# A new order of loads and first products, and the low parts of q and k on GpSimd

### What does this kernel compute?

```python
xn = layernorm(x)                                   # x: 8 x 256 x 512
q, k, v = xn @ wq.T, xn @ wk.T, xn @ wv.T           # 32 heads of q, 8 of k and v, 128 wide
q, k = rope(q), rope(k)
s = q @ k.T / sqrt(128)                             # each k head serves 4 q heads
s = where(row >= 107, s * key_scale, s) + causal    # key_scale 0.5, 1.5 or 1 by column
s = softmax(s) @ v @ wo.T
mid = einsum('tf,erf->ter', xn, A)                  # 4 experts of rank 16, the best 2 by xn @ router_w.T
delta = einsum('te,teo->to', gates, einsum('ter,eor->teo', mid, B) * 4)
out = x + s * silu(delta)
```

### What does the change do?

The loads come in a new order: w_k and w_q of the first units stand ahead of w_v, and the tables of the rotation, with the k columns first, are loaded in two parts. Identity and causal mask are no longer loaded: GpSimd makes them with `affine_select`. TensorE projects k first, pass by pass, then q(0), then v. The products of v are in two groups with q(1) between them, and k(1) follows scores(0). The subtractions that give the low parts of q and k go from VectorE to GpSimd, and several splits of the opening change their engine or place. The parts of the experts' B are waited for at the split of B alone.

```diff
--- before.py
+++ after.py
@@ -49,7 +49,7 @@
 MASKED = -1e38
 
 
-T_COSQ, T_SINQ, T_COSK, T_SINK, T_RATIO = 0, 256, 512, 768, 1024
+T_COSK, T_SINK, T_COSQ, T_SINQ, T_RATIO = 0, 256, 512, 768, 1024
 T_COLS = T_RATIO + P
 
 RAW, RING = 3, 2
...
@@ -245,19 +244,21 @@
 
             for t in range(TILES):
                 sp.dma_start(x_sb[:, t, :], x[P * t:P * (t + 1), :]).then_inc(x_in[t], 16)
-            sp.dma_start(ident[:, :], identity).then_inc(ident_in, 16)
-            for what, u in (("v", 0), ("k", 0), ("q", 0)):
-                load(what, u)
-            sp.dma_start(causal_sb[:, :], causal).then_inc(causal_in, 16)
-            sp.dma_start(tab[:, :], tables).then_inc(tables_in, 16)
-            for what, u in (("q", 1), ("k", 1)):
+            load("k", 0)
+            load("q", 0)
+            sp.dma_start(tab[:, 0:T_COSQ], tables[:, 0:T_COSQ]).then_inc(k_table_in, 16)
+            load("q", 1)
+            sp.dma_start(tab[:, T_COSQ:], tables[:, T_COSQ:]).then_inc(tables_in, 16)
+            load("v", 0)
+            for what, u in (("k", 1), ("q", 2)):
                 load(what, u)
             sp.dma_start(ar[:, :, :], a_r.rearrange("p (c r) -> p c r", c=DC)).then_inc(experts_in, 16)
+            load("q", 3)
+            load("v", 1)
+            load("o", 0)
             for half in range(2):
-                sp.dma_start(bt[ER * half:ER * (half + 1), :], b_t).then_inc(experts_in, 16)
-            for what, u in (("q", 2), ("v", 1)):
-                load(what, u)
-            for t in range(PAIRS):
+                sp.dma_start(bt[ER * half:ER * (half + 1), :], b_t).then_inc(b_in, 16)
+            for t in range(1, PAIRS):
                 for what, u in step_parts(t):
                     load(what, u)
             for i, (t, cols) in enumerate(CLOSED):
...
@@ -297,27 +298,58 @@
 
                 chunks = slice(DC // 2 * h, DC // 2 * (h + 1))
                 pool.wait_ge(wv_hi_done, 2 * half + h + 1)
+                pool.wait_ge(wv_lo_done, 2 * half + h)
                 if half >= 1:
                     pool.wait_ge(v_proj, TILES)
                 low(wv[1][:, chunks].rearrange("p c o -> p (c o)"), raw_v[:, UNIT * h:UNIT * (h + 1)],
                     wv[0][:, chunks].rearrange("p c o -> p (c o)"), wv_lo_done)
 
+            def q_low(p):
+                pool.wait_ge(qhi_done, p + 1)
+                low(q_late[1][:, p % RING], q_full[:, p % RING, :, P:SEQ], q_late[0][:, p % RING], q_parts)
+
+            def k_low(g):
+                pool.wait_ge(khi_done, g + 1)
+                low(k_parts[1][:, g % RING, :], k_full[:, g % RING, :], k_parts[0][:, g % RING, :], k_parts_done)
+
             nc.gpsimd.memset(minus_half[:, :], -0.5).then_inc(half_done, 1)
+            nc.gpsimd.memset(ones[:, :], 1.0).then_inc(ones_done, 1)
+            pool.wait_ge(ones_done, 1)
+            for dst, done in ((ident, ident_done), (ident_b, identb_done)):
+                nc.gpsimd.affine_select(dst[:, :], ones[:, :], [[1, P]], ALU.is_equal, 0.0, base=0,
+                                        channel_multiplier=-1).then_inc(done, 1)
+            pool.wait_ge(zeros_done, 1)
+            for m in range(2):
+                nc.gpsimd.affine_select(mask[:, m, :], zeros[:, :], [[-1, P]], ALU.is_ge, MASKED, base=0,
+                                        channel_multiplier=1).then_inc(mask_done, 1)
             pool.wait_ge(half_done, 1)
             for t in range(TILES):
 
                 pool.wait_ge(eps_done, t + 1)
                 nc.gpsimd.tensor_tensor(rstd[:, t:t + 1], meanvar[:, t, 1:2], minus_half[:, :], ALU.pow).then_inc(rstd_done, 1)
+            low_part("k", 0)
+            pool.wait_ge(wq_lo_done, 1)
+            low_part("q", 1)
             low_values(0, 0)
-            low_part("k", 0)
-            low_part("q", 0)
-            low_part("q", 1)
+            k_low(0)
+            q_low(0)
             low_part("k", 1)
             low_part("q", 2)
+            low_part(*step_parts(0)[0])
+            q_low(1)
+            pool.wait_ge(wv_lo_done, 2)
             low_values(1, 0)
             low_values(1, 1)
-            for t in range(PAIRS):
-                for what, u in step_parts(t):
+            low_part(*step_parts(0)[1])
+            for t in range(1, PAIRS):
+                parts = step_parts(t)
+                if t < STEPS:
+                    q_low(t + 1)
+                    if t - 1 in SIDE and SIDE[t - 1][0] == "k":
+                        k_low(SIDE[t - 1][1])
+                elif t == STEPS:
+                    q_low(PAIRS - 1)
+                for what, u in parts:
                     low_part(what, u)
 
         @block.tensor
...
@@ -335,6 +367,16 @@
                 for i, (c, w, xs) in enumerate(passes):
                     yield i, lambda: nc.tensor.matmul(dst, parts[w][:, c, :], xs[:, c, :], start=(i == 0),
                                                       stop=(i == len(passes) - 1))
+
+            def project_first_k():
+
+                pe.wait_ge(wk_hi_done, 1)
+                for w, xs, ready in ((0, xT_hi, xhi_done), (0, xT_lo, xlo_done), (1, xT_hi, wk_lo_done)):
+                    pe.wait_ge(ready, 1 if w else TILES)
+                    for c in range(DC):
+                        mm = nc.tensor.matmul(pv_ps[:, 0:SEQ], wk[w][:, 0, c, :], xs[:, c, :],
+                                              start=(w == 0 and xs is xT_hi and c == 0), stop=(w == 1 and c == DC - 1))
+                mm.then_inc(k_proj, 1)
 
             def project_k(g):
                 pe.wait_ge(wk_hi_done, g + 1)
...
@@ -509,19 +549,20 @@
 
             pe.wait_ge(zeros_done, 1)
             keep_clock(WARM_UP)
-            pe.wait_ge(ident_in, 16)
+            pe.wait_ge(ident_done, 1)
             for t in range(TILES):
                 turn_tokens(t, s_ps[1][:, t, :])
                 keep_clock(1)
-            project_v(0, range(TILES), FIRST)
-            project_k(0)
+            keep_clock(2)
+            project_first_k()
             project_q(0, 0)
             project_q(0, 1)
-            project_v(0, range(TILES), LAST)
-            side_work(0)
+            project_v(0, range(TILES), FIRST)
             project_q(1, 0)
             project_q(1, 1)
+            project_v(0, range(TILES), LAST)
             scores(0)
+            side_work(0)
             experts_mid()
             project_q(LEAD, 0)
             project_q(LEAD, 1)
...
@@ -647,24 +688,26 @@
                 act.wait_ge(delta_done, t + 1)
                 nc.scalar.activation(silu[:, t, :], q_ps[:, :], ACT.Tanh).then_inc(tanh_done, 1)
 
-            values_part(0, 0)
             tokens_high(0)
             tokens_high(1)
-            high_part("k", 0)
             high_part("q", 0)
+            high_part("q", 1)
+            values_part(0, 0)
             k_high(0)
+            values_part(0, 1)
+            act.wait_ge(wk_hi_done, 1)
+            high_part("k", 1)
+            q_high(0)
+            high_part("q", 2)
+            high_part(*step_parts(0)[0])
             values_high(0, 0)
             values_high(0, 1)
-            q_high(0)
-            side_out(0)
-            high_part("q", 2)
             values_part(1, 0)
+            q_high(1)
             exponents(0, 0)
             exponents(0, 1)
+            mid_out()
             values_part(1, 1)
-            q_high(1)
-            mid_out()
-            high_part(*step_parts(0)[0])
             high_part(*step_parts(0)[1])
             for t in range(1, STEPS):
                 parts = step_parts(t)
...
@@ -912,56 +946,42 @@
                 dve.wait_ge(y_gated, i + 1)
                 tt(y[:, t, cols], y[:, t, cols], x_sb[:, t, cols], ALU.add).then_inc(y_final, 1)
 
-            def masks_out():
-                dve.wait_ge(ident_in, 16)
-                nc.vector.tensor_copy(ident_b[:, :], ident[:, :]).then_inc(identb_done, 1)
-                dve.wait_ge(causal_in, 16)
-                nc.vector.tensor_copy(mask[:, :, :], causal_sb[:, :].unsqueeze(1).to_broadcast([P, 2, P]))\
-                    .then_inc(mask_done, 1)
-
             nc.vector.memset(zeros[:, :], 0.0).then_inc(zeros_done, 1)
             spread(0)
             mean_variance(0)
             spread(1)
+            mean_variance(1)
             normalise(0)
-            mean_variance(1)
             normalise(1)
-
-            dve.wait_ge(wv_hi_done, 1)
-            dve.wait_ge(v_in[1], 16)
-            nc.vector.tensor_copy(wv[0][:, DC // 2:].rearrange("p c o -> p (c o)"), raw_v[:, UNIT:]).then_inc(wv_hi_done, 1)
+            dve.wait_ge(k_in[0], 16)
+            nc.vector.tensor_copy(wk[0][:, 0].rearrange("p c o -> p (c o)"), raw_k[:, 0, :]).then_inc(wk_hi_done, 1)
             for t in range(TILES):
                 tokens_low(t)
 
+            dve.wait_ge(wq_hi_done, 1)
+            tt(wq[1][:, 0].rearrange("p h c o -> p (h c o)"), raw_q[:, 0, :],
+               wq[0][:, 0].rearrange("p h c o -> p (h c o)").bitcast(F32), ALU.subtract).then_inc(wq_lo_done, 1)
```

(60 more changed lines are left out.)

### What does the profiler show before the change?

The page is one execution under the profiler, slowest core; times in us unless marked ns, Lnnn a source line. Parts: engine busy times, 40 slices in busy tenths (PEclk is TensorE's granted clock), DMA queues, the critical chain, the costliest instruction groups (busy, mean ns, idle before and its releaser), DMA issues.

```text
span 202.1 us, 3259 instructions; the slowest of 8 cores (198.3 to 202.1 us)
## 1 busy us (share of the span) xinstructions
PE 180.0 (89%) x1156; PEld 158.7 (79%) x1156; DVE 162.7 (80%) x314; ACT 99.5 (49%) x237; POOL 96.9 (48%) x50
## 2 busy tenths in 40 slices
PE   7429996799998999999899979989999899998992
PEld 7317996799897878987789868978898789876771
DVE  1469599996959987999799988999799879686835
ACT  2070063755653656276527653656456543655810
POOL 0266627793534744474446544564446540304400
PEclk9975999699999999999999999999999999999998
DMA  5996997155152315322532242322030303000002
GB/s 145 262 355 188 229 328 280 47 176 192 45 189 85 101 58 174 115 90 84 180 102 86 105 147 116 107 104 107 0 104 0 107 0 105 0 0 3 0 0 104
DMA packets 7808, 23.35 MB, mean 116 GB/s; under 512 B 880, under 2 KB 1520, under 8 KB 7792
## 3 DMA queue, kind: packets, MB, share of 16 engines
q1 hardware_dynamic: 7792, 23.15, 35.2%
HBM read 22.62 MB, written 0.52 MB: 115 GB/s over the span
## 4 chain that ended last, share of the span: by engine, by line
DVE 58%; PE 21%; ACT 10%; DMA 5%; issue 4%; SPq 1%; DVEq 0%; ACTq 0%
DVE rot_q L745 10%; ACT s_ps L617 8%; DVE probs L806 7%; PE q_ps L336 6%; DVE pT_lo L812 5%; PE y_ps L377 5%; DVE q_ps L738 5%; DVE q_full L753 5%; DMA raw_v<-w_v 5%; PE y_ps L498 4%; DVE minus_max L792 4%; DVE attn_lo L816 4%; DVE s_ps L790 3%; DVE rot_k L760 3%; DVE minus_max L794 3%
## 5 line engine op out<-in xcount | busy, mean ns | idle before, releaser
L271 POOL TENSOR_TENSOR wo_lo<-raw_o,wo_hi 128x1024 fp32r<-128x1024 f32 x16 | 38.3, 2391 | 51.2 <-ACT wo_hi L565 51.2
L271 POOL TENSOR_TENSOR wq_lo<-raw_q,wq_hi 128x1024 fp32r<-128x1024 f32 x16 | 38.7, 2420 | 29.4 <-ACT wq_hi L565 27.6
L336 PE MATMUL q_ps<-xT_hi,wq_hi 128*128 128x256 f32 x128 | 33.2, 293 | 7.8 <-DVE q_full L753 7.2
L617 ACT ACTIVATE s_ps<-s_ps,minus_max 128x128 f32<-128x128 f32 x64 | 25.3, 397 | 26.2 <-DVE minus_max L794 26.2
L336 PEld LDWEIGHTS q_ps<-xT_hi,wq_hi 128*128 128x128 f32 x128 | 24.9, 195 | 9.3 <-ACT wq_hi L565 5.4
L336 PE MATMUL q_ps<-xT_lo,wq_hi 128*128 128x256 f32 x128 | 32.0, 284 | 0.0
L625 ACT ACTIVATE pT_hi<-s_ps 128x768 fp32r<-128x768 f32 x16 | 13.0, 812 | 36.0 <-PE s_ps L454 35.8
L498 PE MATMUL y_ps<-wo_hi,attn_hi 128*128 128x512 f32 x64 | 25.7, 401 | 0.3 <-DVE attn_lo L816 0.3
L336 PEld LDWEIGHTS q_ps<-xT_lo,wq_hi 128*128 128x128 f32 x128 | 24.9, 194 | 0.7
L498 PE MATMUL y_ps<-wo_hi,attn_lo 128*128 128x512 f32 x64 | 25.4, 396 | 0.0
L498 PE MATMUL y_ps<-wo_lo,attn_hi 128*128 128x512 f32 x64 | 25.3, 396 | 0.0
(11 more groups left out here) (125 smaller groups left out, 422.3 us busy)
## 6 DMA issues: line engine op xcount, KB each, us to landing
raw_q<-w_q SPq DMA_DIRECT2D x16, 512.0 KB, 3.3
raw_o<-w_o SPq DMA_DIRECT2D x16, 512.0 KB, 3.3
raw_v<-w_v SPq DMA_DIRECT2D x4, 512.0 KB, 8.1
raw_k<-w_k SPq DMA_DIRECT2D x8, 256.0 KB, 3.6
tab<-tables SPq DMA_DIRECT2D x1, 576.0 KB, 9.7
x_sb<-x SPq DMA_DIRECT2D x2, 256.0 KB, 3.5
bt<-b_t SPq DMA_DIRECT2D x2, 128.0 KB, 9.5
out<-y SPq DMA_DIRECT2D x1, 256.0 KB, 2.0
```

The source lines that it names most:

```text
L271: nc.gpsimd.tensor_tensor(dst, src, hi.bitcast(F32), ALU.subtract).then_inc(done, 1)
L336: yield i, lambda: nc.tensor.matmul(dst, parts[w][:, c, :], xs[:, c, :], start=(i == 0), stop=(i == len(passes) - 1))
L617: a = nc.scalar.activation(s, s, ACT.Exp, bias=minus_max[:, rows, h:h + 1], accum_out=row_sum[:, rows, h:h + 1])
```

### How fast was the old version?

| | before |
|---|---|
| time, median of 3 runs | 204.58 us (204.14 to 204.84) |
| the profiled execution: its time, its span on the slowest core | 203.9 us, 202.1 us |
| busy: TensorE, weight load, VectorE, ScalarE, GpSimd | 180.0, 158.7, 162.7, 99.5, 96.9 us |
| mean granted TensorE clock, cores 0 to 7 | 0.963 to 0.99 |
| chain that ended last | VectorE 58%, TensorE 21%, ScalarE 10%, DMA 5% |
| read from HBM by a core | 22.62 MB |

### What happened to the run time?

The kernel now needs 3.3% more time.

The changed kernel took 213.66 us (median of 4 runs, 211.72 to 217.06) against 204.71 us for the kernel before in the same job. The ratio is 1.0332 (95% interval 1.0269 to 1.0396): slower, where 199.5 us was forecast. Ratios in this document leave out executions in which one die ran over 1% longer than the other at a lower clock, or that were over 1.5% above the fastest of their kernel.

The account below looks back on a forecast made before the run. The prediction took TensorE as the fullest engine in steady state, mostly waiting for VectorE's q_full, and underused in the opening. 204.6 - 3.5 (opening) - 2 (steady state) = 199.1 us, stated as 199.5, range 196.5 to 203.0.

Parts of the forecast that it names:

- GpSimd, 48% busy, has room: Steady state: GpSimd, 48% busy, gets about 18 us more work and has room; q_lo is needed a whole step later.
- The steady steps: Steady state: q_lo and k_lo (10.8 + 7.7 us) leave VectorE, mostly hidden under the exponents; saving taken as 2 us.
- TensorE's wait for q_full: Steady state: TensorE's wait for VectorE's q_full, 4.2 us after 40 us, caps the gain from the moved subtractions.
- The opening: Start of the kernel: w_k and w_q loaded ahead of w_v let TensorE start sooner; saving called 3.5 us.
- The k product: Opening: starts only at 20 us before; should start near 10 us with 256 KB of w_k loaded first.
- scores(0), forecast to move by 4 us: Opening: scores(0) was taken to move from 31 us to about 27.
- the products of w_v: Opening: w_v's products on TensorE should follow from 15 us without a gap.
- the wait for q_full in front of q(2): Opening: this 3 us wait should go, its rotation no longer behind the experts' split (2.51 us) and row maxima.
- GpSimd's four selections: Opening, slower case: selections ahead of rstd hold back the tokens and TensorE idles into the lower clock; 1 us.
- The way to a slower kernel that was named: q_lo behind 2.4 us weight subtractions delays scores, 0.2 us in 14 steps, plus 1 us in front: 208.4 us; slower 0.12.

### Why was the prediction wrong?

The main cause. The change took the subtractions that make the low parts of q and k off VectorE and put them into GpSimd's queue in front of the weights' subtractions. With that GpSimd has no gap left over the arithmetic of the experts' routing, in which a VectorE operation on 2 elements per partition takes 0.15 us undisturbed. The inputs of these operations lie in SBUF, and each of them that met a running subtraction of GpSimd lasted until that one ended, 2.28 us in the longest case of step 5. Step 5 took 14.9 us in place of 11.4, step 7 15.0 in place of 11.45, and steps 5 to 9 together 61.28 us in place of 52.96 on core 0. Of these 8.3 us, 7.0 are the two long steps and 1.1 is step 8, where the granted clock was down to 0.68 behind the second wait. That cost core 0 the whole 8.4 us by which it was ahead in step 4 (row sums at 72.09 us in place of 80.47). The move alone, with the old opening, took 4.2% more than the kernel before (212.95 against 204.41 us). With the weights put first on GpSimd, and all else of the change in place, the same steps took 52.98 us, and the one execution with all cores at their clock 199.44 us. With the routing placed behind the rotation of q, and GpSimd's order as in the change, steps 5 and 7 took 11.85 and 11.47 us. Extra GpSimd subtractions in the kernel before, into tiles that nothing reads, made it 5.1% slower in the same steps.

The second part. In every execution of the changed kernel some cores had a mean granted clock of 0.81 to 0.90; in the profiled one they went to 0.81 at 104 us (cores 2 and 3) or between 124 and 128 us (4 and 5) and stayed there to the end. By the medians of the cores that were not lowered, the loss in the routing steps is 203.4 - 196.1 = 7.3 us. From 204.5 us, less the 4.9 us of the opening, plus 7.3 us, one comes to 206.9 us; the two executions that the ratio compares took 210.9 and 211.7 us, and so, as an estimate from these numbers, about 4.4 us are left for the lower clock. It can cost more: with the weights first on GpSimd, where the waits are short, 3 of 4 executions still took 212 us, with one pair of cores at 0.85. So the waits make the kernel slower without the low clock, and the low clock does so without the waits.

Point by point:

- The step that failed is that GpSimd, 48% busy, has room for the two subtractions. The room was real as a share of the span (112 of 210 us busy after), but it was asked only whether GpSimd could finish in time, not whom a busy GpSimd stops. The very rows it rested on showed the price: k_lo on VectorE, at 0.96 us mean against 0.42 us undisturbed, took 1.51 us in four of its eight instances, each ending 0.3 us behind GpSimd's subtraction for w_k. Taking it off VectorE did not take the wait away; it passed to the next operations of VectorE with their operands in SBUF, and those are many and short. The forecast had no term for it; it measured 7.3 us.
- The steady steps were forecast to gain 2 us from the move, capped by TensorE's wait for q_full, the rotated q: they gained nothing. That wait did shrink, from 3.2 to 0.6 us on core 0 from 60 to 140 us, but only because the wait for the probabilities, 6.5 us, took its place. With the weights first on GpSimd it is 3.2 us again, and from step 4 to the last sums that kernel takes 107.24 us and the one with the new opening but without the move 107.15 us.
- The opening was forecast to save 3.5 us: alone it saved 4.9 us (204.41 to 199.47 us), and not all of it on the way that was named. The k product did start near 9 to 10 us. But scores(0), forecast to move by 4 us, moved by 1.8 us (median start over the cores 29.6 us before, 27.8 us with the opening alone), because the products of w_v, forecast to follow without a gap, waited 1.9 to 3.8 us for the high part of w_v from ScalarE. The rest came from the wait for q_full in front of q(2), 3.0 us on every core before, which went, as forecast, to 0.2 us on core 2. That the sum came out near is in part luck.
- GpSimd's four selections, which make the identity and the mask, were feared to hold back the tokens: they took 0.27 to 0.29 us each and were over at 2.1 us, before the statistics were ready (4.8 us).
- The way to a slower kernel that was named, a late q_lo in each step, did not come: q_lo took 0.76 us on GpSimd, TensorE had no wait for it, and on core 0 the steps without routing kept their length (54.26 us against 54.20 from step 10 on). The time was slower than the 208.4 us of that way, by another mechanism.
- A core that stays at a clock of 0.81 was in neither the sum nor the range.

What stays open is what makes cores go to 0.81 and stay there. Counted as cores with a mean clock below 0.93, it showed in 5 of 5 executions of the changed kernel, 3 of 4 with the weights first, 10 of 13 with the routing late, 3 of 5 with the old opening, the move and the routing late, 1 of 4 with the opening alone, 0 of 4 with the move alone, 0 of 6 with more work for GpSimd, and 2 of the 36 of the kernel before whose clocks are on record. The counts are small and come from several chips; the kernel before, run beside the others there, had such cores in 1 of 7, 1 of 17 and 0 of 11 executions. The waits of the routing are not needed for it, as it had begun by 22 us in an execution with the routing late, before any routing, nor does GpSimd's work alone bring it. Most of the kernels in which VectorE no longer subtracts q and k show it, but the move alone does not. No run here settles it.

### What carries over to other kernels?

Before work goes to GpSimd, list VectorE's operations that have all their inputs in SBUF and see what GpSimd runs beside each: a 0.15 us operation can last as long as the subtraction that it meets, and a chain of them meets one after the other. In a profile such a wait is no idle time; it shows as a small operation with a long duration that ends with an instruction of the other engine. When an operation is moved away that has so far taken such a wait, ask which operation takes it next. Keep GpSimd's long instructions away from such chains: here another order of its instructions took the long steps from 14.9 to 11.8 us. Beside VectorE's operations with an input in PSUM they did no harm (rot_q 0.68 to 0.69 us throughout). Placing the small tiles of the routing in PSUM was not measured.

### What did the runs show of the hardware?

- A GpSimd subtraction of fp32 takes 0.74 us for 128x256, 1.30 for 128x512 and 2.39 for 128x1024 when it is not held up; VectorE takes 0.41 us for 128x256 undisturbed, and 1.5 us when it met GpSimd's 128x512.
- After one operation has waited, the next often runs in 0.15 us, at the border between two GpSimd instructions, and the one behind it waits again: of six routing operations in a row three took 2.28, 1.26 and 2.22 us and three 0.15 us.
- A steady granted clock of 0.81 held for 80 us and more on cores 2 and 3 with TensorE busy, while cores 0, 1, 6 and 7 of the same execution were at 1.00 from 140 us on; in the kernel with the routing late it held on cores 6 and 7 from 22 to 160 us. A core at 0.81 took 11.55 and 9.95 us for two steps that take 11.0 and 9.18 us at 1.00. The Trainium skill, "TensorE: Matmul & The Clock Gate", tells in its Part 1 of a limiter at 13/16 (81.2%) that takes a whole die once a third core of it runs dense matmuls. The level agrees with the 0.81 here. The reach differs: in the profiled executions it was pairs of cores, 2 and 3 of one die and 4 and 5 of the other, and in 34 of 36 executions of the kernel before no core fell though all eight ran; by this rule alone every kernel here would have run at 0.81 throughout. The measurement decides.
